# Layer normalisation of the local layers on eight cores: the unshifted half of the row is read from SBUF and not passed through TensorE

## The chip, the cores and the metric

The kernel is one launch on the 8 cores of one Trainium2 chip. Each core works alone on its own window of tokens; there is no exchange between cores. A time is the device time of one execution in microseconds, that of the slowest core. Engines are called PE (TensorE), DVE (VectorE), ACT (ScalarE), POOL (GpSimd) and SP (SyncE, which here only issues DMAs).

## What is computed

A block of a Flamingo-like model: a cross-attention, a mixture of experts, a second cross-attention, and then a stack of six local-attention layers with a gated feed-forward each. The change lies in the stack. Cut to what matters:

```python
def shift_tokens(t):
    a, s = jnp.split(t, 2, -1)
    s = jnp.pad(s, ((0, 0), (1, 0), (0, 0)))[:, :-1]
    return jnp.concatenate([a, s], -1)

def ffn_layer(x, g, bln, W1, b1, W2, b2):
    mu = x.mean(-1, keepdims=True)
    var = ((x - mu) ** 2).mean(-1, keepdims=True)
    xn = (x - mu) / jnp.sqrt(var + 1e-05) * g + bln
    hg = xn @ W1 + b1
    a, gate = jnp.split(hg, 2, -1)
    return a * jax.nn.gelu(gate, approximate=False) @ W2 + b2

for i in range(DEPTH):            # DEPTH = 6, rows of 128 columns
    x = attn_layer(shift_tokens(x), Wqkv[i], q_scale[i], k_scale[i], Wo[i]) + x
    x = ffn_layer(shift_tokens(x), ln_g[i], ln_b[i], W1[i], b1[i], W2[i], b2[i]) + x
```

`shift_tokens` leaves columns 0 to 63 of a token where they are and takes columns 64 to 127 from the token before. The feed-forward therefore normalises a row that is half its own and half its predecessor's.

## The kernel before, in words

A core's window is 384 tokens, 3 tiles of 128 tokens (a token to a partition). A front part (to about 91 us) does the two cross-attentions and the experts. Then comes `local_stage`, the part that the change touches. It walks over 14 units of (layer, tile); 13 of them are "whole" (attention and feed-forward) and one makes keys and values only. Most whole units attend in two groups of heads, some in one.

The order is written by hand. Each engine has a function `step(this, next)` that is run for each pair of neighbouring units: the attention's second part and the feed-forward of unit `this` are interleaved with the projections, rotations and root iterations of unit `next`. Each engine works strictly in its own order; what passes from engine to engine is held by counting semaphores. `PE`'s part of a step has, after the attention of `this`: `project_out`, `transpose_heads(next, 0)`, `shift_mid(this)`, `transpose_heads(next, 1)`, `project_v(next, 1)`, `transpose_normed(this)`, `scores(next, 0)`, `gate_rows` and `up_rows`, `transpose_heads(next, 2)` and `(next, 3)`, `down`, `transpose_x`, `scores`.

The tiles around the change:

- `mid` (SBUF, two buffers by the parity of the unit's number `a`) is the row after attention, written by DVE in `new_mid` (L1608).
- `shift_mid` (L1269 to L1272) makes the shifted row in the PSUM bank `MX[0]`: a product with the identity for the columns that stay, a product with a shift matrix for the other half, and a third product that fetches the last token of the tile before.
- `ln_stats` on DVE (L1574 to L1578) waits for `mid_shifted` and takes mean and variance of the 128 columns in `MX[0]`. Ahead of it in DVE's order stands `sum_squares(next, 3)` with L1516, behind it the first three root steps (L1530, L1532, L1534).
- `ln_power` on POOL (L1720) raises variance + 1e-5 to the power -1/2. In POOL's order the joins of `next` stand ahead of it (`join`, L1689: `heads` = `kept` + `turned`, all in SBUF) and `add_mid` stands right behind it (L1714: `midb` = `midb` + `mid`, all in SBUF).
- `ln_rows` on DVE (L1584) subtracts the mean and multiplies by the root: PSUM in, `xn` in SBUF out. Behind it stand the other root steps (L1536 to L1540), which POOL's `normalise(next, 2)` (L1697) and DVE's `normalise_last` need.
- `transpose_normed` on PE (L1277) transposes `xn`; ACT copies it out, and the feed-forward's products follow.

Front and local stage share `minus_half` and the transposing identity. L683 is the front's own form of the normed rows: SBUF in (`x_all`), SBUF out (`xn_all`).

Of the kernel before, what the change touches and what calls it, by code (L numbers as in the profile page):

```python
# [19 lines left out]
ALU = mybir.AluOpType  # L20
# [3 lines left out]
P = 128  # L24
D = 128
# [64 lines left out]
class Memory:  # L90
# [13 lines left out]
    def sem(self, name):  # L104
        return self.ctx.enter_context(self.nc.semaphore(name))
# [6 lines left out]
def need(eng, s, value):  # L112

    if value > 0:
        eng.wait_ge(s, value)
# [886 lines left out]
def local_buffers(mem):  # L1002

    lb = Weights()
    shelf = Shelf(mem, 0)
    lb.v_raw = shelf.put("v_raw", [P, 2, INNER])
    lb.v_win = shelf.put("v_win", [P, 2, INNER])
    lb.probs = shelf.put("probs", [P, 2, 8 * SEEN])
    lb.pT = shelf.put("pT", [P, 2, 512])
    lb.gel = shelf.put("gel", [P, FC, P])  # L1010
    assert shelf.offset == FRONT_AT
    lb.xs = shelf.put("xs", [P, P + 1])
    lb.kT = shelf.put("kT", [P, PAIRS, WIN + P])
    lb.qT = shelf.put("qT", [P, PAIRS, 4, HALF])
    lb.aT = shelf.put("aT", [P, PAIRS, P])
    lb.floor = shelf.put("floor", [P, HEADS])
    lb.factor = shelf.put("factor", [P, 2, 3, HEADS])
    lb.cos_l = shelf.put("cos_l", [P, 2, 2, HD])
    lb.sin_l = shelf.put("sin_l", [P, 2, 2, HD])
    lb.row_top = shelf.put("row_top", [P, 2, 8])  # L1020
    lb.rowsum = shelf.put("rowsum", [P, 2, 8])
    lb.rowinv = shelf.put("rowinv", [P, 2, 8])
    lb.mid = shelf.put("mid", [P, 2, D])
    lb.midb = shelf.put("midb", [P, D])
    lb.st = shelf.put("st", [P, 6])
    lb.mv = shelf.put("mv", [P, 2, 2])
    lb.lnr = shelf.put("lnr", [P, 2, 2])
    lb.xn = shelf.put("xn", [P, D])
    lb.xnT = shelf.put("xnT", [P, P])
    lb.hT = shelf.put("hT", [P, FC, P])  # L1030
    lb.squares = shelf.put("squares", [P, 4, 512])
    lb.kept = shelf.put("kept", [P, 4, 512])
    lb.turned = shelf.put("turned", [P, 4, 512])
    lb.heads = shelf.put("heads", [P, 4, 512])
    lb.magic = mem.sbuf("magic", [P, HEADS], I32)
    lb.band16 = mem.sbuf("band16", [P, TILES, 2, SEEN], BF16)
    lb.setup_done, lb.band_ready = mem.sem("setup_done"), mem.sem("band_ready")
    return lb


def local_stage(mem, w, lw, lb, f, x_all, x_in, ident, ident16, bank, gate, out, block):
# [18 lines left out]
    pT, aT, mid, midb, st, mv, lnr = lb.pT, lb.aT, lb.mid, lb.midb, lb.st, lb.mv, lb.lnr  # L1060
    floor, magic, xn, xnT, gel, hT = lb.floor, lb.magic, lb.xn, lb.xnT, lb.gel, lb.hT
    minus_half, shift = f.minus_half[:, 0:1], lw.shift

    QK, SC, TR, MX = bank[0:2], bank[2:4], bank[4:6], bank[6:8]
# [15 lines left out]
    normed, normed_last, keys_kept, mid_done, xn_done, hidden_done, x_done = (  # L1080
        sem(n) for n in ("normed", "normed_last", "keys_kept", "mid_done", "xn_done", "hidden_done", "x_done"))
    summed, inverted = sem("summed"), sem("inverted")
    rotated, max_step, shifted = (sem(n) for n in ("rotated", "max_step", "shifted"))
    ln_step, ln_root, midb_done, tables_done, bias_ready = (
        sem("local_" + n) for n in ("ln_step", "ln_root", "midb_done", "tables_done", "bias_ready"))
# [1 line left out]
    v_placed = sem("v_placed")  # L1087
    ROOT = 8
    NF = 3 + ROOT
    LN = 3  # L1090

    def keys(n):

# [2 lines left out]
    def whole(n):  # L1096

        return keys(n) and UNITS[n][2] == WHOLE
# [57 lines left out]
    def _(pe):  # L1156
# [104 lines left out]
        def shift_mid(i):  # L1261

            a = WHOLES[i]
            pe.wait_ge(mid_done, a + 1)
            need(pe, hidden_done, FC * a)
            if whole(i + 1):
                pe.wait_ge(rotated, PIECES[i + 1] + 3)
            half = D // 2
            pe.matmul(MX[0][:, 0:half], ident[:], mid[:, a % 2, 0:half], start=True, stop=True)  # L1269
            ins = pe.matmul(MX[0][:, half:D], shift[:, 0, :], mid[:, a % 2, half:D], start=True, stop=a == 0)  # L1270
            if a > 0:
                ins = pe.matmul(MX[0][:, half:D], shift[:, 1, :], mid[:, 1 - a % 2, half:D], start=False, stop=True)  # L1272
            ins.then_inc(mid_shifted, 1)

        def transpose_normed(i):
# [29 lines left out]
        def step(this, next):  # L1305
# [21 lines left out]
            if whole(this):  # L1327
                shift_mid(this)
# [159 lines left out]
    def _(dve):  # L1488
# [81 lines left out]
        def ln_stats(i):  # L1570
            a = WHOLES[i]
            need(dve, ln_root, a)
            dve.wait_ge(mid_shifted, a + 1)
            dve.bn_stats(st[:], MX[0][:, 0:D]).then_inc(ln_step, 1)  # L1574
            dve.wait_ge(ln_step, LN * a + 1)
            dve.bn_aggr(mv[:, a % 2, :], st[:]).then_inc(ln_step, 1)
            dve.wait_ge(ln_step, LN * a + 2)
            dve.tensor_scalar(lnr[:, a % 2, 0:1], mv[:, a % 2, 1:2], 1e-5, None, ALU.add).then_inc(ln_step, 1)  # L1578

        def ln_rows(i):  # L1580
            a = WHOLES[i]
            dve.wait_ge(ln_root, a + 1)
            need(dve, xn_T, a)
            dve.tensor_scalar(xn[:], MX[0][:, 0:D], mv[:, a % 2, 0:1], lnr[:, a % 2, 1:2], ALU.subtract, ALU.mult)\  # L1584
                .then_inc(xn_done, 1)

        def hidden(j, c):
# [23 lines left out]
        def step(this, next):  # L1611
# [34 lines left out]
            if whole(this):  # L1646
                ln_stats(this)
# [3 lines left out]
            if whole(this):  # L1651
                ln_rows(this)
# [25 lines left out]
    def _(pool):  # L1678
# [37 lines left out]
        def ln_power(i):  # L1716

            a = WHOLES[i]
            pool.wait_ge(ln_step, LN * (a + 1))
            pool.tensor_tensor(lnr[:, a % 2, 1:2], lnr[:, a % 2, 0:1], minus_half[:], ALU.pow).then_inc(ln_root, 1)  # L1720
# [40 lines left out]
def program(nc, w, out):  # L1761
    with ExitStack() as ctx:
        mem = Memory(nc, ctx)
        bank = [mem.psum(f"bank{k}") for k in range(8)]
        lw = local_weights(mem)
        lb = local_buffers(mem)
        f = front_buffers(mem)
        block = ctx.enter_context(nc.Block())
# [20 lines left out]
        def _(pool):  # L1789
            front_gpsimd(pool, f, lb)  # L1790

        local_stage(mem, w, lw, lb, f, f.xn, f.x_all, f.ident, f.ident16, bank, f.gates_t[:, 3:4], out, block)


# [81 lines left out]
```

## Time and profile before

| | |
|---|---|
| time, median of 3 runs | 437.24 us (436.73 to 442.06) |
| the profiled execution as a run | 436.5 us |
| its span on the slowest core (the page) | 434.7 us, cores 428.1 to 434.7 |
| PE busy | 343.7 us (79%) |
| DVE busy | 301.7 us (69%) |
| ACT busy | 229.4 us (53%) |
| POOL busy | 200.3 us (46%) |
| L1584, normed rows, local stage | 13 times, 410 ns |
| L1689, joins, POOL | 54 times, 1269 ns |

The page is that of the slowest core. The span is what lies between its first and last instruction; the run's time has 1.8 us around it. Busy shares are averages over a front of 91 us and a local stage of 343 us. A duration in the trace includes the time that an instruction, once started, is held up.

### The profile page before, as it was taken

The numbers are of one execution on the slowest core, as the hardware profiler recorded it, in microseconds if no ns is written. First come the engines' busy times: TensorE is split into PE (matmuls) and PEld (weight loads), VectorE is DVE, ScalarE is ACT, GpSimd is POOL, SyncE is SP. The second block draws the span as 40 slices with busy tenths as digits, with TensorE's granted clock in tenths as the row PEclk, the third lists the DMA queues.
The fourth block names the chain that finished last, engine by engine and source line by source line (L and its number), as shares of the span: only waits on it lengthen the run. The fifth ranks groups of instructions, "written<-read, shape, count | busy, mean of one in ns | idle before, by whom it ended". The sixth has DMA issues, their size and how long they took to land.

```text
span 434.7 us, 9357 instructions; the slowest of 8 cores (428.1 to 434.7 us)
## 1 busy us (share of the span) xinstructions
PE 343.7 (79%) x3529; PEld 241.6 (56%) x3529; DVE 301.7 (69%) x790; ACT 229.4 (53%) x443; POOL 200.3 (46%) x226
## 2 busy tenths in 40 slices
PE   3977996983889988767888888878787878787674
PEld 3864763942556766424656556564556455554473
DVE  1456697568496966396979797958887797868502
ACT  1345413432456565535675766656476747664522
POOL 3463043536263736263737374653747374636200
PEclk9999887785588888868999999989999999998965
DMA  8859970001101050101010601052102410110100
GB/s 202 203 127 256 277 246 14 2 1 37 38 0 50 2 195 2 34 0 50 2 50 2 209 22 50 2 153 100 48 3 72 180 49 2 52 24 7 44 2 9
DMA packets 19479, 30.60 MB, mean 70 GB/s; under 512 B 6624, under 2 KB 13931, under 8 KB 18667
## 3 DMA queue, kind: packets, MB, share of 16 engines
q1 hardware_dynamic: 19347, 29.97, 24.3%
q8 instruction: 28, 0.46, 0.4%
q14 instruction: 16, 0.13, 0.1%
q10 hardware_dynamic: 88, 0.04, 0.0%
HBM read 22.04 MB, written 0.10 MB: 51 GB/s over the span
## 4 chain that ended last, share of the span: by engine, by line
PE 27%; POOL 25%; issue 25%; DVE 18%; ACT 2%; DMA 1%; POOLq 0%; SPq 0%; DVEq 0%; ACTq 0%
POOL heads L1689 12%; POOL heads L1697 5%; POOL probs L1703 5%; PE bank L1215 4%; PE bank L1285 2%; PE bank L433 2%; PE bank L1196 2%; PE bank L1300 2%; DVE xn_all L683 2%; PE bank L1292 2%; POOL lnr L1720 2%; DVE row_top L1555 1%; DVE probs L1561 1%; PE bank L381 1%; DMA s_wk<-in_L_xattn_W_K 1%
## 5 line engine op out<-in xcount | busy, mean ns | idle before, releaser
L1689 POOL TENSOR_TENSOR heads<-kept,turned 128x512 f32<-128x512 f32 x54 | 68.0, 1269 | 14.5 <-DVE turned L1504 14.5
L1697 POOL TENSOR_TENSOR heads<-heads,factor 128x512 f32<-128x512 f32 x41 | 48.7, 1202 | 53.1 <-DVE factor L1540 53.1
L1703 POOL TENSOR_TENSOR probs<-probs,rowinv 128x512 f32<-128x512 f32 x22 | 22.5, 1042 | 85.1 <-DVE rowinv L1568 85.1
L1175 PE MATMUL bank<-wqkv,xs 128*128 128x512 f32 x108 | 57.5, 659 | 1.8 <-ACT xs L1391 1.7
L1196 PE MATMUL bank<-ident,heads 128*128 128x128 f32 x216 | 36.3, 309 | 18.2 <-POOL heads L1697 18.1
L1196 PEld LDWEIGHTS bank<-ident,heads 128*128 128x128 f32 x216 | 27.8, 160 | 25.0 <-POOL heads L1697 24.9
L1498 DVE TENSOR_TENSOR kept<-bank,cos_l 128x512 f32<-128x512 f32 x54 | 37.0, 685 | 3.3 <-ACT squares L1396 3.3
L1555 DVE TENSOR_REDUCE row_top<-bank 128x8 f32<-128x512 f32 x22 | 15.2, 692 | 31.8 <-PE bank L1215 31.3
L1380 ACT COPY qT<-bank 64x512 f32<-64x512 f32 x52 | 30.1, 580 | 12.9 <-PE bank L1196 12.6
L1504 DVE TENSOR_TENSOR turned<-bank,sin_l 128x512 f32<-128x512 f32 x54 | 36.8, 681 | 0.0
L1512 DVE TENSOR_REDUCE factor<-squares 128x8 f32<-128x512 f32 x54 | 36.3, 675 | 0.0
L1396 ACT ACTIVATE squares<-bank 128x512 f32<-128x512 f32 x54 | 30.1, 597 | 10.2 <-PE bank L1175 9.7
L1181 PE MATMUL bank<-wqkv,xs 128*128 128x512 f32 x56 | 34.4, 700 | 0.9 <-DVE turned L1504 0.9
L1375 ACT COPY kT<-bank 128x512 f32<-128x512 f32 x28 | 16.4, 586 | 35.2 <-PE bank L1196 35.2
L1257 PEld LDWEIGHTS bank<-wo,aT 128*128 128x128 f32 x208 | 27.0, 209 | 11.2 <-ACT aT L1423 11.1
L1175 PEld LDWEIGHTS bank<-wqkv,xs 128*128 128x128 f32 x108 | 19.9, 206 | 20.1 <-issue 15.0
L1257 PE MATMUL bank<-wo,aT 128*128 128x128 f32 x208 | 29.1, 298 | 2.0 <-ACT aT L1423 1.2
L1224 PE MATMUL bank<-ident,probs 128*128 128x128 f32 x88 | 15.6, 304 | 16.8 <-POOL probs L1703 16.7
L1215 PEld LDWEIGHTS bank<-kT,qT 128*64 128x64 f32 x704 | 24.1, 147 | 7.1 <-issue 7.1
L1215 PE MATMUL bank<-kT,qT 128*64 128x64 f32 x704 | 27.3, 235 | 0.0
L1224 PEld LDWEIGHTS bank<-ident,probs 128*128 128x128 f32 x88 | 10.0, 147 | 29.5 <-POOL probs L1703 29.3
L1248 PEld LDWEIGHTS bank<-pT,v_win 64*64 64x64 f32 x768 | 20.9, 145 | 9.2 <-ACT pT L1413 8.7
(207 smaller groups left out, 762.0 us busy)
## 6 DMA issues: line engine op xcount, KB each, us to landing
wqkv<-in_L_ffn_Wqkv SPq DMA_DIRECT2D x6, 1536.0 KB, 9.3
v_win<-v_raw SPq DMA_DIRECT2D x21, 256.0 KB, 3.2
v_win<-v_raw SPq DMA_DIRECT2D x18, 128.0 KB, 3.1
w<-in_L_ffn_W SPq DMA_DIRECT2D x6, 341.0 KB, 8.5
w_ew<-in_L_ffn_ew SPq DMA_DIRECT2D x2, 512.0 KB, 5.5
w<-in_L_ffn_W SPq DMA_DIRECT2D x2, 384.0 KB
s_wk<-in_L_xattn_W_K SPq DMA_DIRECT2D x1, 512.0 KB, 5.8
s_wq<-in_L_xattn_W_Q SPq DMA_DIRECT2D x1, 512.0 KB, 7.5
```

What stands on the lines that cost most here:

```text
L1175: pe.matmul(PIECE[p][:], xs[:, 0:P], wqkv[:, layer % 2, first:first + 512], start=True, stop=True).then_inc(qk_out, 1)
L1181: pe.matmul(VALUES[c][:], xs[:, 0:P], wqkv[:, UNITS[n][0] % 2, first:first + 512], start=True, stop=True).then_inc(v_out, 1)
L1196: ins = pe.transpose(TR[p % 2][:, P * k:P * k + P], heads[:, p, P * k:P * k + P], ident[:])
L1215: ins = pe.matmul(sc[HALF * half:HALF * half + HALF, SEEN * u:SEEN * u + SEEN], qT[:, pair, 2 * block + half, :], kT[:, pair, first:first ...
L1257: ins = pe.matmul(MX[1][:, 0:D], aT[:, k, :], wo[:, UNITS[i][0], k, :], start=(k == 0), stop=(k == PAIRS - 1))
L1380: ins = act.copy(qT[rows, pairs, :, WIN * h:WIN * h + WIN], src)
L1498: dve.tensor_tensor(by_head(kept[:, p, :]), by_head(PIECE[p][:]), table, ALU.mult)
L1504: dve.tensor_tensor(halves(turned[:, p, :]), halves(PIECE[p][:])[:, :, ::-1, :], table, ALU.mult)\
L1512: dve.tensor_reduce(factor[:, p // 2, 0, cols], by_head(squares[:, p, :]), AX, ALU.add).then_inc(root_step, 1)
L1689: pool.tensor_tensor(heads[:, p, :], kept[:, p, :], turned[:, p, :], ALU.add).then_inc(joined, 1)
L1697: pool.tensor_tensor(h, h, r, ALU.mult).then_inc(normed, 1)
L1703: pool.tensor_tensor(p, p, r, ALU.mult).then_inc(probs_done, 1)
```

## The change

The identity's product is gone from `shift_mid`; `MX[0]` now holds only the 64 shifted columns, at its columns 0 to 63. `ln_stats` takes statistics in two halves, the first from `mid` in SBUF, the second from PSUM, and joins them in the aggregate, which reads 12 numbers instead of 6. `ln_rows` writes the first half of `xn` from `mid` and the second from PSUM. The count of `ln_step` per unit goes from 3 to 4. The buffer `st` is 6 numbers larger, and the buffers behind it on the shelf move by as much.

```diff
-    lb.st = shelf.put("st", [P, 6])
+    lb.st = shelf.put("st", [P, 2, 6])
...
-    LN = 3
+    LN = 4
...
             half = D // 2
-            pe.matmul(MX[0][:, 0:half], ident[:], mid[:, a % 2, 0:half], start=True, stop=True)
-            ins = pe.matmul(MX[0][:, half:D], shift[:, 0, :], mid[:, a % 2, half:D], start=True, stop=a == 0)
+            ins = pe.matmul(MX[0][:, 0:half], shift[:, 0, :], mid[:, a % 2, half:D], start=True, stop=a == 0)
             if a > 0:
-                ins = pe.matmul(MX[0][:, half:D], shift[:, 1, :], mid[:, 1 - a % 2, half:D], start=False, stop=True)
+                ins = pe.matmul(MX[0][:, 0:half], shift[:, 1, :], mid[:, 1 - a % 2, half:D], start=False, stop=True)
             ins.then_inc(mid_shifted, 1)
...
         def ln_stats(i):
             a = WHOLES[i]
             need(dve, ln_root, a)
+            dve.wait_ge(mid_done, a + 1)
+            dve.bn_stats(st[:, 0, :], mid[:, a % 2, 0:D // 2]).then_inc(ln_step, 1)
             dve.wait_ge(mid_shifted, a + 1)
-            dve.bn_stats(st[:], MX[0][:, 0:D]).then_inc(ln_step, 1)
-            dve.wait_ge(ln_step, LN * a + 1)
-            dve.bn_aggr(mv[:, a % 2, :], st[:]).then_inc(ln_step, 1)
+            dve.bn_stats(st[:, 1, :], MX[0][:, 0:D // 2]).then_inc(ln_step, 1)
             dve.wait_ge(ln_step, LN * a + 2)
+            dve.bn_aggr(mv[:, a % 2, :], st[:].rearrange("p c s -> p (c s)")).then_inc(ln_step, 1)
+            dve.wait_ge(ln_step, LN * a + 3)
             dve.tensor_scalar(lnr[:, a % 2, 0:1], mv[:, a % 2, 1:2], 1e-5, None, ALU.add).then_inc(ln_step, 1)
 
         def ln_rows(i):
...
-            dve.tensor_scalar(xn[:], MX[0][:, 0:D], mv[:, a % 2, 0:1], lnr[:, a % 2, 1:2], ALU.subtract, ALU.mult)\
+            mean, root_of = mv[:, a % 2, 0:1], lnr[:, a % 2, 1:2]
+            dve.tensor_scalar(xn[:, 0:D // 2], mid[:, a % 2, 0:D // 2], mean, root_of, ALU.subtract, ALU.mult)
+            dve.tensor_scalar(xn[:, D // 2:D], MX[0][:, 0:D // 2], mean, root_of, ALU.subtract, ALU.mult)\
                 .then_inc(xn_done, 1)
```

On DVE, before, in a step whose two units are both whole, from the statistics to the root step behind the normed rows (`bank` is the PSUM bank `MX[0]`):

```order
L1516 SCALAR_TENSOR_TENSOR factor<-factor,floor 128x16
L1574 BN_STATS st<-bank 128x6
L1576 BN_AGGR mv<-st 128x2
L1578 TENSOR_SCALAR lnr<-mv 128x1
L1530 SCALAR_TENSOR_TENSOR factor<-factor,magic 128x16
L1532 TENSOR_TENSOR factor<-factor 128x16
L1534 TENSOR_TENSOR factor<-factor 128x16
L1584 TENSOR_SCALAR xn<-bank,mv,lnr 128x128
L1536 SCALAR_TENSOR_TENSOR factor<-factor 128x16
```

The same place of the changed kernel, whose lines have other numbers:

```order
L1515 SCALAR_TENSOR_TENSOR factor<-factor,floor 128x16
L1573 BN_STATS st<-mid 128x6
L1575 BN_STATS st<-bank 128x6
L1577 BN_AGGR mv<-st 128x2
L1579 TENSOR_SCALAR lnr<-mv 128x1
L1529 SCALAR_TENSOR_TENSOR factor<-factor,magic 128x16
L1531 TENSOR_TENSOR factor<-factor 128x16
L1533 TENSOR_TENSOR factor<-factor 128x16
L1586 TENSOR_SCALAR xn<-mid,mv,lnr 128x64
L1587 TENSOR_SCALAR xn<-bank,mv,lnr 128x64
L1535 SCALAR_TENSOR_TENSOR factor<-factor 128x16
```

Two instructions are added, each beside the one that it was split from; nothing else on DVE moved.

On PE, before, from the first transposes of the next unit's heads to the scores (`heads` are transposed in fours):

```order
L1196 MATMUL bank<-ident,heads 128x128 x4
L1269 MATMUL bank<-mid,ident 128x64
L1270 MATMUL bank<-mid,shift 128x64
L1272 MATMUL bank<-mid,shift 128x64
L1196 MATMUL bank<-ident,heads 128x128 x4
L1181 MATMUL bank<-wqkv,xs 128x512
L1277 MATMUL bank<-ident,xn 128x128
L1210 MATMUL bank<-band,ident 128x512
```

The same place of the changed kernel:

```order
L1196 MATMUL bank<-ident,heads 128x128 x4
L1269 MATMUL bank<-mid,shift 128x64
L1271 MATMUL bank<-mid,shift 128x64
L1196 MATMUL bank<-ident,heads 128x128 x4
L1181 MATMUL bank<-wqkv,xs 128x512
L1276 MATMUL bank<-ident,xn 128x128
L1210 MATMUL bank<-band,ident 128x512
```

One product is gone, and the others keep their order. ACT, POOL and SP have the same instructions in the same order as before.

## Rows read from the trace of the kernel before

**Rows 1.** The page: span of the slowest core, and the last chain's shares by engine.

```profile
span 434.7 us, 9357 instructions; the slowest of 8 cores (428.1 to 434.7 us)
PE 27%; POOL 25%; issue 25%; DVE 18%; ACT 2%; DMA 1%; POOLq 0%; SPq 0%; DVEq 0%; ACTq 0%
```

**Rows 2.** The chain in order of time, one step: start us, us, engine, tile, line.

```profile
227.28 0.84 POOL probs L1703
...
239.68 0.56 POOL lnr L1720
...
240.27 0.42 DVE xn L1584
...
240.73 0.33 PE bank L1277
...
250.03 0.84 POOL probs L1703
```

**Rows 3.** Timeline, PE, same step: start us, us, line, operation, [idle before, releaser].

```profile
237.25 0.43 PE L1269 MATMUL bank<-mid,ident 128*128 128x64 f32 x2 [0.27 <-DVE mid L1608]
...
237.75 0.39 PE L1272 MATMUL bank<-mid,shift 128*128 128x64 f32 x2
...
240.73 0.33 PE L1277 MATMUL bank<-ident,xn 128*128 128x128 f32 x1 [1.29 <-DVE xn L1584]
```

**Rows 4.** Timeline, DVE and POOL, same step.

```profile
237.23 2.49 POOL L1689 TENSOR_TENSOR heads<-kept,turned 128x512 f32<-128x512 f32 x2
...
237.83 0.71 DVE L1516 SCALAR_TENSOR_TENSOR factor<-factor,floor 128x16 f32<-128x16 f32 x1
...
238.46 0.28 DVE L1574 BATCH_NORM_STATS2 st<-bank 128x6 f32<-128x128 f32 x1
...
239.08 0.68 DVE L1530 SCALAR_TENSOR_TENSOR factor<-factor,magic 128x16 int32<-128x16 int32 x1
...
240.20 0.45 POOL L1714 TENSOR_TENSOR midb<-midb,mid 128x128 f32<-128x128 f32 x1
...
240.59 0.17 DVE L1536 SCALAR_TENSOR_TENSOR factor<-factor 128x16 f32<-128x16 f32 x1
```

**Rows 5.** Waits of DVE from 123 us on: us in total, times, longest.

```profile
DVE st L1574 <- PE bank L1272: 2.7, 3, 1.2
```

**Rows 6.** POOL's L1720 alone: what it sat idle for, us and times.

```profile
  DVE lnr L1578: 13.6, 2
```

**Rows 7.** Timeline of two places of the front, DVE and POOL.

```profile
35.95 2.27 POOL L897 TENSOR_TENSOR s_v_own<-s_vT,w_own 128x1232 f32<-128x1232 f32 x1
...
36.02 2.28 DVE L683 TENSOR_SCALAR xn_all<-x_all,ln_mv,ln_rstd 128x128 f32<-128x128 f32 x1 [0.66 <-POOL ln_rstd L888]
...
92.09 0.46 POOL L1684 TENSOR_TENSOR sin_l<-sin_t,qk_swapped 128x128 f32<-128x128 f32 x1
...
92.19 0.45 DVE L683 TENSOR_SCALAR xn_all<-x_all,ln_mv,ln_rstd 128x128 f32<-128x128 f32 x1
```

**Rows 8.** Three DVE lines: count, ns shortest/median/longest, first and last start, shapes.

```profile
L1584 DVE TENSOR_SCALAR xn<-bank,mv,lnr x13: 409/410/410, 129.3 to 424.3; 128x128 f32<-128x128 f32 x13
L683 DVE TENSOR_SCALAR xn_all<-x_all,ln_mv,ln_rstd x9: 345/346/3306, 31.3 to 92.2; 128x128 f32<-128x128 f32 x9
L1512 DVE TENSOR_REDUCE factor<-squares x54: 673/675/678, 94.6 to 396.5; 128x8 f32<-128x512 f32 x54
```

**Rows 9.** Groups by line and shape, DVE: count, busy us, mean ns, idle before.

```profile
L1498 DVE TENSOR_TENSOR kept<-bank,cos_l 128x512 f32<-128x512 f32 x54 | 37.0, 685 | 3.3 <-ACT squares L1396 3.3
L694 DVE TENSOR_TENSOR s_probs<-bank,s_stat 128x308 f32<-128x308 f32 x6 | 2.6, 468 | 0.0
```

**Rows 10.** Busy by stretch (PE, PEld, DVE, ACT, POOL), then granted clock, DMA share, GB/s.

```profile
288.00:292.00 4.00, 3.89 (x21) 3.56 (x19) 0.93 (x4) 2.62 (x6) 1.52 (x3) 0.57 0.88 213
```

**Rows 11.** The chain in order of time, two steps of one kind.

```profile
289.52 7.64 issue
...
335.85 6.32 issue
```

## The prediction, made before the changed kernel was run

> **What bounds the kernel now.** I read the page first. One execution takes 434.7 us on its slowest core, and the chain that ended last is shared out over PE, POOL, DVE and "issue", none of them with a third [rows 1]. So no engine is the bound; the kernel is one dependent chain that hops between engines, and an edit counts only where it touches that chain.
>
> The chain of waits in order of time shows where. From 227.28 to 250.03 us one whole step of the local stage passes, 22.75 us, and in it every piece of layer normalisation stands on the chain: POOL's power (L1720), DVE's normed rows (L1584) at 240.27, then TensorE's transpose of them (L1277) at 240.73 [rows 2]. The three products of `shift_mid` and the statistics (L1574) are not on it. The timeline says why. TensorE begins the last of the three products at 237.75 and is done with it 0.39 later, at 238.14 [rows 3]. DVE is not ready then: its L1516 started at 237.83 and takes 0.71, to 238.54, and only behind it stand the statistics [rows 4]. L1516 is 16 elements wide and has no reason of its own for 0.71 us: POOL's two joins (L1689, SBUF to SBUF) start at 237.23 and take 2.49 together, so the first ends at about 238.48, and L1516 ends with it. L1530, at 239.08, takes 0.68, to 239.76, and ends with the second join, at 239.72 [rows 4]. The reader is to see two things. DVE instructions with SBUF operands end when the running POOL instruction ends; and POOL reaches its power only at 239.68 because of the joins, 0.6 us after the statistics are ready (L1530 started at 239.08).
>
> TensorE then waits: L1277 shows 1.29 us of idle time before it, released by L1584 [rows 3].
>
> **The change, part by part.** There are 13 units with a layer normalisation (L1584 x13) [rows 8].
>
> The product with the identity. Three products start 237.25 to 237.75, so one is worth (237.75 - 237.25) / 2 = 0.25 us of TensorE [rows 3]. What follows (a transpose, the second value projection) moves forward by that, and then TensorE stands at L1277 all the same, which has waited 1.29 us. Value in an ordinary step: 0. Were the cover gone (DVE waiting for the product), it would be worth 0.25. This is so in few steps: DVE waited for L1272 three times, 2.7 us in all [rows 5]. And only in two of the 13 did POOL's power in turn wait for the statistics, 13.6 us together [rows 6]; there POOL has nothing else to do, and the 0.25 counts. In the third it still had the joins.
>
> The statistics, one instruction of 128 columns made into two of 64. Columns cost (685 - 468) / (512 - 308) = 1.06 ns each, from two PSUM-reading tensor operations [rows 9], so 64 are 0.07 us. A 64-column instruction is 0.28 - 0.07 = 0.21, and instructions with no wait between them overlap by about 0.08 (the normed rows end at 240.27 + 0.41 = 240.68, L1536 starts at 240.59 [rows 2, 4]). The pair takes about 0.35 instead of 0.28. The first half no longer waits for TensorE, but it stands behind L1516. The aggregate reads 12 numbers instead of 6; I take 0.01. So the statistics are ready 0.08 later, against 0.6 of cover under the joins: 0. L1530, queued behind them, starts 0.08 later and still ends with the join. In the two steps where POOL waits, the last part is shorter by 0.07 and a product earlier by 0.25: -0.3 each.
>
> The normed rows, one instruction made into two. This is the expensive part. The second half still reads PSUM: 0.41 - 0.07 = 0.34. The first half now reads SBUF and writes SBUF, as L683 of the front does: 345 ns for 128 columns where nothing is in the way, 3306 where something is [rows 8]. What is in the way is POOL: at 36.02 L683 took 2.28, to 38.30, while POOL's L897 ran from 35.95 to 38.22; at 92.19 it took 0.45, to 92.64, while L1684 ran from 92.09 to 92.55 [rows 7]. Both times it ended 0.08 to 0.09 behind POOL's instruction. In the local stage exactly this meets the new instruction every time: POOL follows its power at once with `add_mid` (L1714, two SBUF inputs), 240.20 to 240.65, and the normed rows start at 240.27 [rows 2, 4]. The old instruction, reading PSUM, took the same 409 to 410 ns in all 13 cases beside it [rows 8]. So I expect the first half to end at 240.65 + 0.05 (0.08 less 0.03 for half as many columns) = 240.70, the second to start 0.08 before that and to end at 240.62 + 0.34 = 240.96 to 240.98. Before, it was 240.68. Cost: 0.30 us. The lower bound, with no stall: the first half cannot be under 0.31, so 240.27 + 0.31 - 0.08 + 0.34 = 240.84, cost 0.16. Upper bound: both halves one after the other with no overlap behind the stall, 240.70 + 0.34, cost 0.38.
>
> Behind the normed rows on DVE stand the last five root steps (L1536 is the first [rows 4]) and `normalise_last`; POOL's third `normalise` waits for them, and TensorE's transposes for it. In TensorE's queue behind L1277 stand the band product, scores, gate and up rows. Both sides move by the same 0.30, so nothing absorbs it before the next step's probabilities.
>
> Sum: 11 ordinary steps x 0.30 = +3.3; two steps -0.3 + 0.3 = 0. The profiled execution was 436.5 us as a run (span 434.7), and the median is 437.24; the sum goes on either: 439.8 and 440.5. I forecast 440.5.
>
> One rule speaks for the edit. The Trainium skill, VectorE: DVE Perf Modes, section "Why PSUM operands drop a tier", says that a PSUM operand holds fp32 work at one element per cycle, while SBUF to SBUF can run at two. The rows agree in size (345 ns against 410 for the same 128 columns and two pointer scalars [rows 8]). Taken alone it would leave out POOL and give the lower bound of 0.16 per step, so 438.9.
>
> **The rivals.**
>
> *No stall.* The half ends before POOL matters, because it is only 64 wide: 11 x 0.16 = 1.8, less 2 x 0.16 (0.3 gained, 0.16 lost), so +1.5 and 438.7. For it: the overlap is short. Against: L683 at 92.19 met a POOL instruction of the same 0.46 and was held to its end [rows 7]. It is what the page on VectorE's modes would give by itself.
>
> *The statistics stall.* The first statistics now read SBUF at 238.46, while the second join runs until 239.72. If they are held like L1516, they end at 239.80, the second half at 239.93, aggregate and epsilon at about 240.35, and the power starts at 240.44 instead of 239.68: +0.76, plus the 0.30, in 11 steps = 11.7 and 448.9. This ends slower by over 2%. It decides from 0.8 us per step (8.7 us / 11). Against it: L1512, one SBUF input of 512 columns, takes 673 to 678 ns in all its 54 cases, joins or not [rows 8]. No row shows statistics from SBUF beside a running POOL instruction. The Trainium skill, GPSIMD Engine Reference, section "Key points", names as contending only VectorE instructions in a two-port mode or with two SBUF inputs; by that rule this rival falls.
>
> *The product was worth its time.* If the profile's order of events hides that TensorE's part counts everywhere, and the halves cost nothing: 13 x 0.25 = 3.2 gained, 434.0. Not slower than before. Against: 238.14 against 238.54 [rows 3, 4].
>
> *The clock.* TensorE's wait before L1277 grows from 1.29 to 1.29 + 0.25 + 0.30 = 1.84 us. In one step the granted clock fell to 0.57 right behind this place [rows 10], and the chain's wait there was 7.64 us where the same kind of step without it has 6.32: 1.3 us [rows 11]. Each added dip is 1.3: one gives 441.8, three 444.4; it passes 2% (8.7) from five, (8.7 - 3.3) / 1.3 = 4.2.
>
> **How the numbers follow.** The forecast 0.54, own range 439 to 442; no stall 0.17; one to three more dips 0.12; five or more 0.02; statistics stall 0.07; the product counts 0.08. From 437.0 to 444.5 lie the first three, 0.83, less a little for the run's own spread: 0.8. Two per cent (8.7 us) is about what a measurement of this kernel can tell from no change. Faster by that has no case, 0.01; slower has the statistics and many dips, 0.08; within it 0.91.
>
> **What the next profile would show.** L1272's kind of product once less per unit. The statistics from SBUF at about 0.21 to 0.22 us; if they show 1.3, the second rival holds. The first half of the normed rows at 0.43 to 0.45 (0.31 if not held), always ending about 0.05 behind `add_mid`; the second at 0.34. L1277 starts 0.7 to 0.8 behind the start of the normed rows instead of 0.46, and the step from one probability to the next takes 23.05 instead of 22.75. The forecast is wrong if the step stays at 22.75 or goes down, or if the first half is under 0.35.

## The result and the profile after

The changed kernel takes 449.83 us (median of 4 runs, 448.15 to 451.9) against 436.99 us (4 runs); the ratio is 1.027 with a 95% interval of 1.015 to 1.039. The forecast was 440.5 us within 437.0 to 444.5, and no change by 2%. It was wrong: the time lies above the range, and the loss of 12.8 us is four times the 3.3 that were forecast. That the kernel is slower is clear; whether by more than 2% the interval leaves open. In some executions one half of the chip (cores 0 to 3 or 4 to 7) is slower than the other at a lower clock; medians are of all executions, ratios only of those without this, and of the traces only that of the kernel "changed, 256 columns elsewhere" has it, on cores 0 to 3.

The page of the profiled execution (451.9 us as a run): span and cores, busy TensorE and VectorE, and the granted clock in 40 slices.

```profile
span 450.1 us, 9331 instructions; the slowest of 8 cores (435.3 to 450.1 us)
...
PE 353.4 (79%) x3503; PEld 250.3 (56%) x3503; DVE 306.1 (68%) x816; ACT 229.1 (51%) x443; POOL 200.2 (44%) x226
...
PEclk9999876775678886779999998989699989897856
```

The clock row of the kernel before:

```profile
PEclk9999887785588888868999999989999999998965
```

26 product records are gone (two for each of the 13 products) and 26 DVE instructions have come, as the diff says; yet PE is busy 9.7 us longer (353.4 against 343.7) with less to do. That is the first sign of where the time went.

The timeline of one ordinary step of the slowest core, DVE and POOL. It answers [rows 4].

```profile
243.46 2.50 POOL L1692 TENSOR_TENSOR heads<-kept,turned 128x512 f32<-128x512 f32 x2
...
244.06 0.71 DVE L1515 SCALAR_TENSOR_TENSOR factor<-factor,floor 128x16 f32<-128x16 f32 x1
244.69 0.21 DVE L1573 BATCH_NORM_STATS2 st<-mid 128x6 f32<-128x64 f32 x1
244.83 0.21 DVE L1575 BATCH_NORM_STATS2 st<-bank 128x6 f32<-128x64 f32 x1
...
245.39 0.60 DVE L1529 SCALAR_TENSOR_TENSOR factor<-factor,magic 128x16 int32<-128x16 int32 x1
245.91 0.55 POOL L1723 TENSOR_TENSOR lnr<-lnr,minus_half 128x1 f32<-128x1 f32 x1
...
246.43 0.46 POOL L1717 TENSOR_TENSOR midb<-midb,mid 128x128 f32<-128x128 f32 x1
246.50 0.43 DVE L1586 TENSOR_SCALAR xn<-mid,mv,lnr 128x64 f32<-128x64 f32 x1
246.85 0.33 DVE L1587 TENSOR_SCALAR xn<-bank,mv,lnr 128x64 f32<-128x64 f32 x1
247.11 0.16 DVE L1535 SCALAR_TENSOR_TENSOR factor<-factor 128x16 f32<-128x16 f32 x1
```

DVE does nearly what was forecast. The statistics from SBUF (L1573) take 0.21 us beside a running join and are not held. L1529 still ends with the second join. The first half of the normed rows (L1586) starts 0.07 behind `add_mid` (L1717) and ends 0.04 behind its end. The lines by themselves (count, ns shortest/median/longest, first and last start):

```profile
L1573 DVE BATCH_NORM_STATS2 st<-mid x13: 214/215/227, 127.9 to 437.5; 128x6 f32<-128x64 f32 x13
...
L1577 DVE BATCH_NORM_AGGREGATE mv<-st x13: 208/209/209, 128.3 to 438.9; 128x2 f32<-128x12 f32 x13
...
L1586 DVE TENSOR_SCALAR xn<-mid,mv,lnr x13: 434/434/437, 129.7 to 439.9; 128x64 f32<-128x64 f32 x13
...
L1587 DVE TENSOR_SCALAR xn<-bank,mv,lnr x13: 330/331/332, 130.1 to 440.3; 128x64 f32<-128x64 f32 x13
...
L1723 POOL TENSOR_TENSOR lnr<-lnr,minus_half x13: 539/549/555, 129.1 to 439.4; 128x1 f32<-128x1 f32 x13
```

The starts of POOL's power give the lengths of the steps. Four of them in a row (timeline, POOL, slowest core):

```profile
221.31 0.56 POOL L1723 TENSOR_TENSOR lnr<-lnr,minus_half 128x1 f32<-128x1 f32 x1
...
245.91 0.55 POOL L1723 TENSOR_TENSOR lnr<-lnr,minus_half 128x1 f32<-128x1 f32 x1
...
268.93 0.55 POOL L1723 TENSOR_TENSOR lnr<-lnr,minus_half 128x1 f32<-128x1 f32 x1
...
293.53 0.55 POOL L1723 TENSOR_TENSOR lnr<-lnr,minus_half 128x1 f32<-128x1 f32 x1
```

The middle step takes 23.02 us, the other two 24.60. In the kernel before, an ordinary step takes 22.75 [rows 2]. So there are steps of two lengths; the short one is 0.27 us longer than before. What is different in the long one shows in the next two views. First TensorE's timeline: the short step at 247 us, the long one at 270 us.

```profile
243.49 0.43 PE L1269 MATMUL bank<-mid,shift 128*128 128x64 f32 x2 [0.28 <-DVE mid L1611]
243.76 0.39 PE L1271 MATMUL bank<-mid,shift 128*128 128x64 f32 x2
...
247.24 0.33 PE L1276 MATMUL bank<-ident,xn 128*128 128x128 f32 x1 [1.79 <-DVE xn L1587]
...
248.80 0.93 PE L1284 MATMUL bank<-xnT,w 128*128 128x128 f32 x6
...
270.25 0.33 PE L1276 MATMUL bank<-ident,xn 128*128 128x128 f32 x1 [1.79 <-DVE xn L1587]
...
272.05 1.65 PE L1284 MATMUL bank<-xnT,w 128*128 128x128 f32 x6
```

Then the busy times by stretch of the same core (the stretch's length, PE, PEld, DVE, ACT, POOL, then the granted clock, the DMA share and GB/s):

```profile
248.00:250.00 2.00, 2.00 (x40) 1.93 (x37) 1.85 (x4) 0.30 (x2) 1.81 (x2) 1.00 0.96 262
...
268.00:270.00 2.00, 0.46 (x2) 0.00 (x0) 1.77 (x8) 1.38 (x3) 1.90 (x3) 1.00 0.00 0
270.00:272.00 2.00, 1.75 (x34) 1.38 (x34) 1.67 (x7) 0.46 (x1) 0.81 (x1) 0.87 0.69 197
272.00:274.00 2.00, 2.00 (x13) 1.95 (x10) 1.38 (x2) 0.26 (x1) 1.57 (x3) 0.50 0.27 74
274.00:276.00 2.00, 2.00 (x16) 2.00 (x16) 0.86 (x3) 1.14 (x5) 0.00 (x0) 0.78 0.00 0
```

TensorE's wait for the normed rows has grown from 1.29 us [rows 3] to 1.79. Behind it, in the long step, the granted clock stands at 0.50, the lower of the two levels (1.2 GHz instead of 2.4), and six products that take 0.93 us take 1.65. The step is longer by 24.60 - 23.02 = 1.58 us. That such products count is seen in the kernel before, where the same six (L1285 there) stand on the chain:

```profile
242.36 0.86 PE bank L1285 x6
```

How the 15.4 us of the slowest cores' spans (450.1 - 434.7) divide: from the first to the last power the kernel after takes 439.4 - 129.1 = 310.3 us, the kernel before 423.7 - 128.7 = 295.0 (starts of its L1720). Between them lie 12 steps. At most 12 x 0.27 = 3.2 us is the longer undisturbed step. About 12 us is left; I put it down to the clock, by subtraction here and by the experiments below.

**Counting the falls.** For all experiments I use one count. On each of the 8 cores, 8 steps lie between the fourth and the twelfth power (about 217 to 399 us in the kernel before), 64 in all; before that stretch many cores stand at 0.81, so it is left out. A step is counted as a fall when it is over 0.5 us longer than the shortest of its kind in the same trace (the kinds: the next unit attends in two groups of heads, or in one). Before: 10 of 64. After: 36 of 64. Each count is of one traced execution. The kernels ran on different chips, each beside the kernel before, so ratios are compared and not microseconds. The last unit's step, where the clock falls on every core, is given as a mean beside it: 24.7 us before, 26.3 after.

The traces also hold the stretches in which the granted clock stood at 0.50, and where these begin says more than the length of a step. Between the fourth and the twelfth power they are of two sorts in every kernel here: some begin 0.4 to 2.3 us behind the start of the transpose of the normed rows, which is right behind the wait in question, and all others begin 18 us or more behind it, elsewhere in the step. Before, on the 8 cores together: 9 behind the wait and 8 elsewhere. After: 28 behind the wait and 9 elsewhere. What the change added lies behind this wait.

### The profile page after: what moved, and what is told of

Same layout as the page of the kernel before. It is cut to its first block and busy times, and to the rows that moved or that the text cites. A ratio compares the mean times of both kernels' runs of the same rounds, so it can differ in the third digit from the quotient of the medians.

```text
span 450.1 us, 9331 instructions; the slowest of 8 cores (435.3 to 450.1 us)
## 1 busy us (share of the span) xinstructions
PE 353.4 (79%) x3503; PEld 250.3 (56%) x3503; DVE 306.1 (68%) x816; ACT 229.1 (51%) x443; POOL 200.2 (44%) x226
## 5 line engine op out<-in xcount | busy, mean ns | idle before, releaser
L1175 PE MATMUL bank<-wqkv,xs 128*128 128x512 f32 x108 | 58.4, 670 | 1.8 <-ACT xs L1390 1.7
L1196 PE MATMUL bank<-ident,heads 128*128 128x128 f32 x216 | 35.0, 301 | 18.2 <-POOL heads L1700 17.9
L1196 PEld LDWEIGHTS bank<-ident,heads 128*128 128x128 f32 x216 | 27.4, 158 | 24.7 <-POOL heads L1700 24.7
L1181 PE MATMUL bank<-wqkv,xs 128*128 128x512 f32 x56 | 35.8, 726 | 0.5 <-DVE turned L1503 0.5
L1257 PEld LDWEIGHTS bank<-wo,aT 128*128 128x128 f32 x208 | 28.1, 215 | 11.4 <-ACT aT L1422 10.9
L1215 PEld LDWEIGHTS bank<-kT,qT 128*64 128x64 f32 x704 | 26.5, 159 | 7.2 <-issue 7.2
L1215 PE MATMUL bank<-kT,qT 128*64 128x64 f32 x704 | 29.9, 249 | 0.0
```

What stands on the lines that cost most here:

```text
L1175: pe.matmul(PIECE[p][:], xs[:, 0:P], wqkv[:, layer % 2, first:first + 512], start=True, stop=True).then_inc(qk_out, 1)
L1181: pe.matmul(VALUES[c][:], xs[:, 0:P], wqkv[:, UNITS[n][0] % 2, first:first + 512], start=True, stop=True).then_inc(v_out, 1)
L1196: ins = pe.transpose(TR[p % 2][:, P * k:P * k + P], heads[:, p, P * k:P * k + P], ident[:])
L1215: ins = pe.matmul(sc[HALF * half:HALF * half + HALF, SEEN * u:SEEN * u + SEEN], qT[:, pair, 2 * block + half, :], kT[:, pair, first:first ...
L1257: ins = pe.matmul(MX[1][:, 0:D], aT[:, k, :], wo[:, UNITS[i][0], k, :], start=(k == 0), stop=(k == PAIRS - 1))
```

## The experiments

The theory after the result: TensorE's longer wait for the normed rows makes the granted clock fall in more steps, and this, not the DVE work itself, is most of the loss. The rivals: the SBUF half beside POOL does harm of its own; the removed product itself brings the falls; the work that TensorE does in a step counts, and not where it waits; statistics from SBUF cost something.

### The product put back

```diff
+            pe.matmul(MX[0][:, half:D], ident[:], mid[:, a % 2, 0:half], start=True, stop=True)
             ins = pe.matmul(MX[0][:, 0:half], shift[:, 0, :], mid[:, a % 2, half:D], start=True, stop=a == 0)
```

> The changed kernel with the product with the identity put back, ahead of the shifted ones, into 64 columns of the bank that nothing reads; DVE's two halves stay. Theory (the longer wait of TensorE ahead of the transpose of the normed rows lets the granted clock fall in more steps): the wait is 1.57 us instead of 1.79, the undisturbed step stays at 23.02 us, and there are fewer falls of the clock: 441 to 446 us. Rival (the two halves alone are the cause, by the shift of the whole step or by the wait past some point below 1.57): as many falls as in the changed kernel, 449 to 451 us.

Measured: 442.13 us, ratio to the kernel before 1.0095 (1.0063 to 1.0128). The undisturbed step is 23.02 us, the wait 1.57, the falls 13 of 64, the last unit 25.2 us. As the theory said. A product of no use to the result, 0.25 us long, is worth about 8 us (its ratio of 1.0095 against 1.027): it moves what follows on TensorE back and so shortens the wait.

### The kernel before without the product

```diff
-            pe.matmul(MX[0][:, 0:half], ident[:], mid[:, a % 2, 0:half], start=True, stop=True)
```

> The kernel before without the product with the identity; statistics and normed rows stay whole and read 64 columns of the bank that hold older numbers, so a part of the computation is left out. Theory: DVE takes its old times, the undisturbed step stays at 22.75 us, TensorE's wait grows from 1.29 to 1.51 us, and some falls are added: 437 to 443 us. If the removed product alone brings the falls: 446 to 449. If it is worth its own time: 434.

Measured: 438.2 us, ratio 1.001 (0.9974 to 1.0046). Step 22.75, wait 1.51, falls 6 of 64. The removal alone costs nothing and gains nothing that can be measured. So the forecast's value of 0 for it in an ordinary step holds. The falls that were expected to be added did not come. Neither the removed product alone (6) nor the two halves alone (13, the run above) bring the 36 falls.

### `add_mid` behind the third `normalise`

```diff
                 ln_power(this)
-                add_mid(this)
             if whole(next):
                 normalise(next, 2)
+            if whole(this):
+                add_mid(this)
```

> The changed kernel with POOL's add_mid moved behind its third normalise, so that POOL is idle when the normed rows start. If the running add_mid holds the first half, it now takes 0.31 us instead of 0.43, the undisturbed step falls from 23.02 to 22.90 us, and TensorE's wait from 1.79 to 1.67 us; the time then 445 to 449 us. If the first half is slow by itself it stays at 0.43 and the step at 23.02 us.

The line of the first half in this kernel:

```profile
L1586 DVE TENSOR_SCALAR xn<-mid,mv,lnr x13: 312/314/435, 126.9 to 429.9; 128x64 f32<-128x64 f32 x13
```

314 ns with POOL idle, 434 beside `add_mid`: POOL's running instruction holds it, shown by moving POOL's work alone. The longest, 434 and 435, are the two cases in which no whole unit follows, so that `add_mid` still runs right behind the power. The undisturbed step is 22.90 us, as expected to the hundredth, and the wait 1.67. The time was misjudged: 442.07 us, ratio 1.0089 (1.0059 to 1.0119), where 445 to 449 was expected. With 0.12 us less of waiting the falls went from 36 to 14, and the falls of the clock begun behind this wait from 28 to 11.

### The wait filled

```diff
+        def fill_wait(i):
+            pe.matmul(MX[1][:, 0:512], ident[:], wo[:, 0, 0:4, :].rearrange("p k n -> p (k n)"), start=True, stop=True)
...
             if whole(this):
+                fill_wait(this)
                 transpose_normed(this)
```

> The changed kernel with one more product of 512 columns on TensorE, whose result nothing reads, behind the second value projection, where TensorE otherwise waits 1.79 us for the normed rows; about 0.86 us of it are filled. Theory of the clock: ordinary steps do not fall any more, 23.02 us each, and the time is 436 to 441 us. Rival (the clock is not the cause, or falls by more work and not by less): 449 us or more.

Measured: 438.36 us, ratio 1.0008 (0.9981 to 1.0035). TensorE, timeline of an ordinary step:

```profile
241.85 0.33 PE L1279 MATMUL bank<-ident,xn 128*128 128x128 f32 x1 [0.94 <-DVE xn L1591]
```

The clock row of its page:

```profile
PEclk9999887785588888778999999999999989999856
```

The step is still 23.02 us, DVE does what it did, and the loss is gone: 5 falls of 64 where none was expected, and no fall of the clock begins behind this wait (28 did). This kernel differs from the changed one by 13 products whose result nothing reads.

### Half the filling in the wait, and the same work elsewhere

The first has 256 columns at the same place. The second has the same 256 columns ahead of the transposes of the probabilities:

```diff
+        def fill_other(i):
+            need(pe, x_done, WHOLES[i])
+            pe.matmul(MX[1][:, 0:256], ident[:], wo[:, 0, 0:2, :].rearrange("p k n -> p (k n)"), start=True, stop=True)
...
             if whole(this):
+                fill_other(this)
                 transpose_probs(this, 0)
```

> The changed kernel with a filling of 256 columns (about 0.43 us) in TensorE's wait for the normed rows. The wait falls from 1.79 to 1.36 us, near the 1.29 of the kernel before; step 23.02 us. Theory (this wait tips the clock): few falls, 438 to 442 us.

> The same 256 columns of work, but ahead of the transposes of the probabilities, in another wait of TensorE (0.79 us); the wait for the normed rows stays at 1.79 us and the step at 23.02. Theory (this one wait tips the clock): the falls stay, 446 to 451 us. Rival (TensorE's work per step counts, wherever it lies): as with the filling in the wait, 438 to 442 us.

Measured: in the wait 437.72 us, ratio 1.0057 (1.0013 to 1.0101), 15 falls of 64, wait 1.36. That is just below the 438 to 442 expected; the kernel before takes 436.01 us on this chip. Elsewhere 448.01 us, ratio 1.0215 (1.0142 to 1.0288), 34 falls of 64. This ratio rests on two executions (444.36 and 445.2 us); on cores 4 to 7 alone the falls are 16 of 32, against 8 of 32 with the columns in the wait. The wait ahead of the transpose of the normed rows in the second:

```profile
243.12 0.33 PE L1280 MATMUL bank<-ident,xn 128*128 128x128 f32 x1 [1.79 <-DVE xn L1592]
```

Equal work per step, equal step (23.02 us), and only the place differs. Right behind the wait begin 15 falls of the clock with the columns in it, and 28 with them elsewhere, as many as in the changed kernel. The rival by which the amount of work counts falls; of the two places, only this wait matters.

### Later rows without any SBUF half

One more instruction in `ln_rows`, ahead of the old one, in the kernel before and in the kernel before without the product:

```diff
+            dve.tensor_scalar(lb.spare[:], MX[0][:, 0:D // 2], mv[:, a % 2, 0:1], lnr[:, a % 2, 1:2], ALU.subtract, ALU.mult)
             dve.tensor_scalar(xn[:], MX[0][:, 0:D], mv[:, a % 2, 0:1], lnr[:, a % 2, 1:2], ALU.subtract, ALU.mult)\
```

> The kernel before, product and whole reads kept, with one more DVE instruction ahead of the normed rows: 64 columns from PSUM into a buffer that nothing reads. The normed rows end about 0.26 us later. Theory (the step's length and TensorE's wait are all that counts): an undisturbed step of 23.01 us, TensorE's wait 1.55 us, and the time of the changed kernel with its product kept, 440 to 444 us. Rival (it matters that SBUF is read beside POOL): 437 to 439 us.

> The same added instruction in the kernel before without the product with the identity (the statistics read older numbers in 64 columns, so a part of the computation is left out). No SBUF half, no split, but the same wait of TensorE as in the changed kernel, 1.77 us, and the same step, 23.01 us. Theory of the clock: 447 to 451 us, as the changed kernel. If the two parts only add up (0.8 us from the product's removal, 4 to 5 from the later rows): 441 to 444 us.

The second has of the change only the missing product and the later rows, and no operand in SBUF; its wait is that of the changed kernel. TensorE in an ordinary step of it:

```profile
247.04 0.33 PE L1277 MATMUL bank<-ident,xn 128*128 128x128 f32 x1 [1.77 <-DVE xn L1585]
```

It takes 451.56 us (4 executions; 447 to 451 was expected), ratio 1.033 (1.0236 to 1.0424), step 22.99, 31 falls of 64, last unit 26.7 us: a loss of the changed kernel's size without its SBUF half. But it does not come by the same way throughout. Only 16 of its falls of the clock begin behind this wait and 23 elsewhere, where the changed kernel has 28 and 9. So it shows that the SBUF half is not needed for such a loss, and not that this one wait makes all of it. The first takes 446.17 us (4 executions), ratio 1.0181 (1.0093 to 1.027), above the 440 to 444 expected, with a wait of 1.55 us, 17 falls of 64 and the last unit at 26.2; of its falls of the clock 10 begin behind this wait and 19 elsewhere. In both kernels some steps are longer at full clock than the theory says: one ordinary step takes 23.34 us on every core, and the steps whose next unit attends in one group take 22.85 where 22.25 (before) + 0.27 = 22.52 would follow. Adding up does not work either: product removed 0.1%, rows later 1.8%, both 3.3%.

### The statistics alone in two halves

```diff
-            dve.bn_stats(st[:], MX[0][:, 0:D]).then_inc(ln_step, 1)
+            dve.wait_ge(mid_done, a + 1)
+            dve.bn_stats(st[:, 0, :], mid[:, a % 2, 0:D // 2]).then_inc(ln_step, 1)
+            dve.wait_ge(mid_shifted, a + 1)
+            dve.bn_stats(st[:, 1, :], MX[0][:, D // 2:D]).then_inc(ln_step, 1)
```

> The kernel before with the statistics alone in two halves, the first from SBUF; product and normed rows as they were. Theory: hidden under POOL's joins, step 22.75 us, time 436 to 439 us. Rival (statistics from SBUF are held by the joins): their first half 1.3 us instead of 0.21, step 23.5 us, 446 us or more.

Measured: 438.73 us, ratio 1.0028 (0.9995 to 1.0061), step 22.74, wait 1.29, 12 falls of 64. Hidden under the joins, as forecast; the rival that statistics from SBUF are held falls. One ordinary step of this kernel, too, is longer on every core, 23.09 us.

### The filling in the kernel before, and with the late `add_mid`

> The kernel before with the 512-column product of the filling added behind the second value projection. Theory of the clock: the steps keep 22.75 us, the falls in the steps whose next unit attends in one group go (22.25 us instead of 23.55), and the time is 433 to 436 us. Rival (the filling delays TensorE in the steps at the lower clock by as much as it gains): 437 to 440 us.

> The changed kernel with add_mid moved behind the third normalise and the 512-column filling: step 22.90 us, wait about 0.8 us, no falls in ordinary steps. 436 to 438.5 us. If the lengths of the undisturbed steps decided everything, it would lie 1 to 1.5 us below the changed kernel with the filling alone, and still above the kernel before.

The kernel before with the filling: 437.7 us, ratio 0.9997 (0.9952 to 1.0042), step 22.74, wait 0.44, 5 falls instead of 10. The falls of the clock behind this wait went (none instead of 9), as the theory says, but the gain did not come, and the time is in the rival's range and not in the 433 to 436 of the theory: the last unit's step takes 25.14 instead of 24.66, and from the first to the fourth power the cores take 88.5 us on average, before 88.3. The changed kernel with both edits: 436.07 us, ratio 0.998 (0.9929 to 1.0032), step 22.90, wait 0.82, 5 falls where none was expected, and no fall of the clock begun behind this wait. Neither beats the kernel before by more than can be measured.

### The waits and the falls side by side

| kernel | undisturbed step, us | wait before the transpose, us | falls of 64 | falls of the clock begun behind the wait + elsewhere | last unit, us | ratio |
|---|---|---|---|---|---|---|
| before, filled | 22.74 | 0.44 | 5 | 0 + 10 | 25.1 | 0.9997 |
| changed, late `add_mid`, filled | 22.90 | 0.82 | 5 | 0 + 11 | 24.6 | 0.998 |
| changed, filled | 23.02 | 0.94 | 5 | 0 + 8 | 24.8 | 1.0008 |
| before | 22.75 | 1.29 | 10 | 9 + 8 | 24.7 | 1 |
| before, statistics in halves | 22.74 | 1.29 | 12 | 11 + 10 | 24.6 | 1.0028 |
| changed, half filled | 23.02 | 1.36 | 15 | 15 + 4 | 24.3 | 1.0057 |
| before, no product | 22.75 | 1.51 | 6 | 5 + 9 | 24.2 | 1.001 |
| before, later rows | 22.99 | 1.55 | 17 | 10 + 19 | 26.2 | 1.0181 |
| changed, product back | 23.02 | 1.57 | 13 | 13 + 7 | 25.2 | 1.0095 |
| changed, late `add_mid` | 22.90 | 1.67 | 14 | 11 + 4 | 24.3 | 1.0089 |
| before, no product, later rows | 22.99 | 1.77 | 31 | 16 + 23 | 26.7 | 1.033 |
| changed, 256 columns elsewhere | 23.02 | 1.79 | 34 | 28 + 6 | 26.3 | 1.0215 |
| changed | 23.02 | 1.79 | 36 | 28 + 9 | 26.3 | 1.027 |

From 1.36 to 1.67 us of waiting there are 13 to 17 falls, but 6 in the kernel before without its product; in the three kernels at 1.77 to 1.79 there are 31 to 36. The order is not strict: without its product the kernel before waits longer and falls less often. Behind the wait itself no fall of the clock begins in the three filled kernels (0.44 to 0.94 us), and 28 begin in the changed kernel; the two kernels with later rows have 19 and 23 elsewhere, where no other kernel here has more than 11.

## Why the prediction was wrong

- *One chain, no engine the bound; the product worth nothing in an ordinary step.* Right: without the product alone the step is 22.75 us and the ratio 1.001.
- *The statistics hidden under the joins.* Right: ratio 1.0028 alone, first half 0.21 us. The aggregate grew by 0.026 us (182 to 208 ns) and not by 0.01, which is hidden as well. The rival in which they are held, whose 448.9 us is nearest to the measured time, is wrong in its mechanism; its nearness is chance.
- *The first half of the normed rows held to the end of `add_mid`, plus 0.05.* Right: `add_mid` ends at 246.43 + 0.46 = 246.89, and the half at 246.50 + 0.43 = 246.93. Forecast 0.43 to 0.45, measured 0.434; second half 0.34 forecast, 0.331 measured. The rival without a stall is wrong (0.31 comes only when POOL is idle). The step was to be 23.05 us and is 23.02, so 0.27 longer and not 0.30.
- *Two steps come out even.* So for the first of them, as far as can be seen: from the second to the third power the shortest step of a core is 20.58 us before and 20.53 after. In the last unit the clock falls on every core and covers it.
- *The sum.* 11 x 0.30 = 3.3 us is near the 11 x 0.27 = 3.0 of undisturbed steps, and that is about a quarter of the loss of 12.8 us.
- *The clock.* This is the step that failed. The text had the mechanism as a rival, with the wait growing to 1.84 us (measured 1.79) and 1.3 us a fall, and then gave one to three added falls 0.12 and five or more 0.02. Measured: 36 falls instead of 10 on 8 cores, 3.3 more per core in those eight steps, and further ones in the early steps and the last unit; on the slowest core about 12 us together. The 1.3 us a fall came from a step whose next unit attends in one group; in an ordinary step one costs 1.58. I priced TensorE's longer wait by what waited behind it, which was nothing, and not by what the wait did to the speed of the work after it. The kernel before had shown a fall right behind this wait [rows 10], and both parts of the change, the product gone (0.22) and the rows later (0.28), lengthen the same wait. The added falls begin right behind it (28 instead of 9), and with the wait filled none does and the ratio is 1.0008.

The Trainium skill, TensorE: Matmul & The Clock Gate, section "What's actually happening", says that a monitor sets TensorE's clock by how busy it has been recently. The runs agree: 13 products of no use, put where TensorE is idle, take the ratio from 1.027 to 1.0008.

**Open.** Why the kernel before without its product falls less often (6) than with it (10), though its wait is longer, is not explained. Nor is the ratio of the kernel with later rows, 1.0181, at only 17 falls; its last unit and its longer full-clock steps carry a part, and most of its falls of the clock begin elsewhere in the step, as do those of its sister without the product. What makes them begin there was not sought. What decides whether a given step falls, at equal waits on the same core, was not tried.

## What to carry to other kernels

Cost a wait of TensorE twice: by what stands behind it, and by the clock of the products that follow. Where a granted clock already falls behind a wait, an edit that lengthens it, though it removes work, can cost several times its own duration; filling it with products that nothing reads, in a bank that is free, shows in one run whether that is so. And an instruction of VectorE that is moved from PSUM to SBUF operands has to be laid beside what POOL runs at that moment: here 64 columns took 0.43 us instead of 0.31.

## What the runs showed of the hardware

- The falls depend on where TensorE is idle, not only on how much it does. 256 columns more per step in a wait of 1.79 us left 15 falls; ahead of the probabilities, with the 1.79 us left as they were, 34.
- With TensorE work removed, TensorE was busier: 353.4 us instead of 343.7 on the slowest cores, for more of its products ran at the lower clock.
- A statistics instruction that reads SBUF is not held by a running POOL instruction: beside a join it took 214 to 216 ns, in 11 units, and with POOL idle 227, in the other two. A tensor-scalar from SBUF is held, at each of 13 meetings (434 to 437 ns).
- In the kernels with the statistics alone in halves and with later rows one ordinary step is 0.35 us longer on every core (23.09 and 23.34 us), at full clock. In the first the time appears as one wait of a DVE instruction with no other engine behind it, 0.46 us, four times on a core; the kernels before and after do not have it (timeline of DVE, a core at full clock):

```profile
242.47 0.20 DVE L1568 RECIPROCAL rowinv<-rowsum 128x8 f32<-128x8 f32 x1 [0.46 <-DVE rowsum L1565]
```

Its cause was not sought.
